# One feed-forward block of a group in front of its neighbour's first numerators, with strip-wise denominators, states and reciprocals, in a sandwich of linear attention and feed-forward

**Profile.** How to read it: one execution, slowest core, us unless ns; L and a number is a source line. 1 busy time by engine, 2 the same in 40 slices (tenths; PEclk the granted TensorE clock), 3 DMA queues, 4 the chain that set the end, 5 groups by cost and what they waited for, 6 DMA issues and landing times.

```text
span 207.8 us, 7974 instructions
## 1 busy us (share of the span) xinstructions
PE 188.1 (91%) x3320; PEld 136.5 (66%) x3320; DVE 158.2 (76%) x382; ACT 129.6 (62%) x306; POOL 116.0 (56%) x210
## 2 busy tenths in 40 slices
PE   5779999868999999999999999999999999998970
PEld 4635777644687657966687667765786658765870
DVE  6789896996698877978697959887797857958132
ACT  3568596377472996379664987199636961335740
POOL 7330550259154288348855487438935684586853
PEclk9999999997999999999999999999999999999998
DMA  4891000000000001000010001000010001000102
GB/s 133 199 277 52 3 6 3 3 0 3 0 5 3 3 0 55 3 3 2 3 54 3 0 3 55 0 3 3 13 42 5 3 3 50 5 3 3 50 9 92
DMA packets 8073, 6.01 MB, mean 29 GB/s; under 512 B 347, under 2 KB 7014, under 8 KB 8038
## 3 DMA queue, kind: packets, MB, share of 16 engines
q1 hardware_dynamic: 8016, 5.51, 9.6%
q10 hardware_dynamic: 22, 0.01, 0.0%
HBM read 3.41 MB, written 2.10 MB: 27 GB/s over the span
## 4 chain that ended last, share of the span: by engine, by line
PE 42%; ACT 21%; DVE 17%; issue 10%; POOL 7%; POOLq 0%; DVEq 0%; ACTq 0%
PE bank_a L1123 10%; PE bank_b L1111 4%; DVE sm L722 4%; ACT sq_scrap L585 4%; PE bank_c L1080 3%; ACT z L563 3%; PE bank_c L948 3%; PE bank_s L1038 3%; PE bank_o L1065 3%; PE bank_s L1032 3%; PE bank_o L1060 2%; PE bank_a L1007 2%; PE bank_c L984 2%; ACT hT L569 2%; PE bank_a L1111 2%
## 5 line engine op out<-in xcount | busy, mean ns | idle before, releaser
L722 DVE TENSOR_TENSOR sm<-bank_s,causal 128x1536 f32<-128x1536 f32 x32 | 55.9, 1747 | 6.6 <-PE bank_s L1038 6.6
L1123 PE MATMUL bank_a<-w2c,act_h 128*128 128x128 f32 x224 | 28.6, 281 | 0.8 <-ACT act_h L577 0.8
L1123 PEld LDWEIGHTS bank_a<-w2c,act_h 128*128 128x128 f32 x224 | 26.1, 191 | 4.8 <-DVE state L770 1.9
L421 POOL TENSOR_TENSOR qkcum<-qT,kcum 128x512 f32<-128x512 f32 x8 | 10.2, 1281 | 30.1 <-issue 17.8
L1038 PE MATMUL bank_s<-qm,kT 32*64 32x256 f32 x512 | 20.4, 374 | 0.0
L1065 PE MATMUL bank_o<-sm,vpad 128*32 128x64 f32 x1024 | 20.2, 219 | 0.0
L408 POOL TENSOR_SCALAR tr<-t,r_t,nb_t 128x128 f32<-128x128 f32 x32 | 17.4, 556 | 0.4 <-POOL nb_t L401 0.2
L1111 PE MATMUL bank_a<-hT,w1c 128*128 128x512 f32 x28 | 16.0, 656 | 1.7 <-ACT hT L569 1.7
L506 ACT ACTIVATE xnT<-bank_b 128x512 f32<-128x512 f32 x7 | 4.2, 597 | 21.3 <-PE bank_b L940 21.3
L577 ACT ACTIVATE act_h<-bank_b,b1c 128x512 f32<-128x512 f32 (+1 forms) x16 | 10.5, 659 | 11.0 <-PE bank_b L1111 11.0
L1111 PE MATMUL bank_b<-hT,w1c 128*128 128x512 f32 (+1 forms) x32 | 17.1, 618 | 0.0
(11 more groups left out here) (147 smaller groups left out, 459.6 us busy)
## 6 DMA issues: line engine op xcount, KB each, us to landing
y<-o_sb SPq DMA_DIRECT2D x7, 256.0 KB, 2.3
x_all<-L_attn_x SPq DMA_DIRECT2D x3, 256.0 KB, 2.8
q_sb<-L_ffn_fc_q SPq DMA_DIRECT2D x2, 256.0 KB, 4.6
s_row<-L_ffn_fc_scales SPq DMA_DIRECT2D x2, 256.0 KB, 7.2
y<-o_sb SPq DMA_DIRECT2D x2, 128.0 KB, 1.8
w_raw<-L_attn_Wk SPq DMA_DIRECT2D x1, 64.0 KB, 2.4
w_raw<-L_attn_Wq SPq DMA_DIRECT2D x1, 64.0 KB, 2.4
w_raw<-L_attn_Wv SPq DMA_DIRECT2D x1, 64.0 KB, 2.2
```

The costliest lines, as they stand in the source:

```text
L421: nc.gpsimd.tensor_tensor(qkcum[:], qT[G % 2][:], kcum[:], ALU.mult).then_inc(qkcum_ready, 1)
L722: nc.vector.tensor_tensor(sm[c % 2][:].rearrange("p g b q -> p g (b q)"), bank_s[:].rearrange("p (g j) q -> p g (j q)", g=QUADS)[:, :, 0:B ...
L1123: last = nc.tensor.matmul(fc2_bank(U)[:, tile(c)], act_h[:, i, tile(c)], w2c[:, i, :], start=i == 0, stop=i == FB - 1)
```

**Timings so far.**

- time, median of 3: 209.55 us (209.28 to 210.97)
- the profiled execution: 209.48 us, its span 207.8 us
- TensorE clock granted, mean: 0.987 of full
- TensorE busy: 188.1 us (91%), 3320 matmuls
- VectorE busy: 158.2 us (76%)
- ScalarE busy: 129.6 us (62%)
- GpSimd busy: 116.0 us (56%)
- chain that ended last: PE 42%, ACT 21%, DVE 17%, issue 10%, POOL 7%

**Computes.**

```
x = x + LN(attention(LN(x)))                  # x: 16 sequences x 256 tokens x 128 features, float32
x = x + LN(h + 0.5 * ffn(h)),  h = LN(x)

attention, 16 heads of 8, in chunks of 128 tokens:
  q, k = elu(LN(x) Wq' + bq) + 1, elu(LN(x) Wk' + bk) + 1;   v = LN(x) Wv' + bv
  num  = tril(q k') v + q S                   # S, z: sums over the chunks before
  den  = sum(q * (cumsum(k) + z))
  out  = (num / den) Wo' + bo
ffn: silu(LN(h)*gamma+beta @ w1 + b1) @ w2 + b2   # w1: 128x512, w2: 512x128, dequantised from int32
```

**Modification.** It does several things together:

- Denominators are made by products that write 32-partition strips (one for each tile), with `headsel8` as weights; their reciprocal has 128 columns. Eight small products (`widen_rden`, TensorE) spread it over the features into the unused columns of `bank_s`. The widening on ScalarE and the transposes into `bank_c` are gone. ScalarE copies `rdT` from `bank_s` behind the readings of k of the next step, and the third scores of a group wait for that copy.
- States, and the products of states and queries, are made in strips of 32 (four small products instead of one), the state in `bank_b` from group 1 on.
- In steps 2 to 6 the transposes of x, all of `fc2` and the k projection stand ahead of the first numerators, instead of around and behind them.
- The normalisation of x on ScalarE moves from the start of a step to a place between the third and the fourth SiLU; its statistics are taken one step earlier.
- In the set-up the zeroing of `vpad[1]` and the dequantisation of w1 leave VectorE, `setup_rows` leaves the front, and the order in the first group and step 1 is another.
- At the end, the output of group 6 on VectorE stands behind the last two residuals.

```diff
+        def state_part(G, b):
+            bank = bank_a if G == 0 else bank_b
+            return bank[:, 2 * D + b * JH * DH:2 * D + (b + 1) * JH * DH]
...
+            def setup_w1():
+                pool.wait_ge(q1_here, 32)
+                nc.gpsimd.tensor_scalar(w1[:], q1_sb[:], -128.0, 1.0, ALU.add, ALU.mult).then_inc(w1_step, 1)
+                pool.wait_ge(w1_step, 1)
+                nc.gpsimd.tensor_tensor(w1[:], w1[:], s1_row[:], ALU.mult).then_inc(w1_step, 1)
+                pool.wait_ge(w1_step, 2)
+                pool.wait_ge(cols_ready, 1)
+                nc.gpsimd.tensor_scalar(w1g[:], w1[:], cols[:, 3:4], 1.0, ALU.mult, ALU.mult).then_inc(w1g_ready, 1)
...
             scale_x(0)
+            masks()
             scale_x(1)
+            nc.gpsimd.memset(vpad[1][:, JH * STEP // 2:], 0.0).then_inc(zeros1_ready, 1)
+            setup_w1()
             products(0)
...
-            def widen_rden(G):
-                act.wait_ge(rden_ready, G + 1)
-                once(act, rdT_in_psum, G - 1)
-                nc.scalar.activation(rden_wide[:].rearrange("p t (h e) -> p (t h) e", e=DH),
-                                     rden[:, :, None].to_broadcast([P, TILES * H, DH]),
-                                     ACT.Copy).then_inc(rden_wide_ready, 1)
-
             def rdT_out(G):
                 act.wait_ge(rdT_in_psum, G + 1)
+                act.wait_ge(sm_ready, 4 if G == 0 else 4 * G + 2)
                 once(act, oT_ready, G - 2)
-                nc.scalar.activation(rdT[G % 2][:], bank_c[:], ACT.Copy).then_inc(rdT_ready, 1)
...
+            nc.scalar.activation(vpad[1][:, 0:JH * STEP // 2], ones[:, 0:1].to_broadcast([P, JH * STEP // 2]), ACT.Copy,
+                                 scale=0.0).then_inc(zeros1_ready, 1)
             act.wait_ge(bias_ready, 1)
             q_out(0)
             k_out(0)
+            act.wait_ge(headrow_in_psum, 1)
+            nc.scalar.activation(headrow[:], bank_s[:, 8, :], ACT.Copy, scale=0.5).then_inc(headrow_ready, 1)
...
             for n in range(1, LAST):
-                if n >= 2:
-                    normalise_x(n + 1)
                 xT_out(n + 1)
+                if n == 1:
+                    rdT_out(n)
                 k_out(n + 1)
                 if n >= 2:
-                    normalise_t(n - 1)
+                    rdT_out(n)
+                normalise_t(n - 1)
                 q_out(n + 1)
                 v_out(n + 1)
-                if n == 1:
-                    normalise_t(n - 1)
                 hT_out(n - 1)
-                qm_out(n + 1, 0, 0)
+                for j in range(2 if n == 1 else 1):
+                    qm_out(n + 1, j, 0)
                 use_silu()
                 silu(n - 1, 0)
                 silu(n - 1, 1)
                 if n >= 2:
                     squares_u(n - 2)
-                widen_rden(n + 1)
                 silu(n - 1, 2)
-                rdT_out(n + 1)
+                if n + 1 < LAST:
+                    normalise_x(n + 2)
                 silu(n - 1, 3)
                 ktok_out(n + 1)
                 if n + 1 < LAST:
                     use_exp()
 
+            rdT_out(LAST)
...
             def invert_den(G):
                 dve.wait_ge(den_in_psum, G + 1)
-                once(dve, rden_wide_ready, G - 1)
-                nc.vector.reciprocal(rden[:], bank_c[:, 0:TILES * H]).then_inc(rden_ready, 1)
+                once(dve, rdT_in_psum, G - 1)
+                nc.vector.reciprocal(rden[:], bank_c[:, 0:P]).then_inc(rden_ready, 1)
 
             def state_out(G):
                 dve.wait_ge(state_in_psum, G + 1)
                 fourth(dve, num_in_psum, G - 2, 3)
-                nc.vector.tensor_tensor(state[G % 2][:], bank_a[:, 2 * D:4 * D].rearrange("p (b f) -> p b f", b=2),
-                                        blockdiag[:, None, :].to_broadcast([P, 2, D]), ALU.mult).then_inc(state_ready, 1)
+                for b in range(2):
+                    last = nc.vector.tensor_tensor(state[G % 2][:, b, :].rearrange("p (g f) -> p g f", g=QUADS),
+                                                   state_part(G, b)[:, None, :].to_broadcast([P, QUADS, JH * DH]),
+                                                   blockdiag[:].rearrange("p (g f) -> p g f", g=QUADS), ALU.mult)
+                last.then_inc(state_ready, 1)
...
-            nc.vector.memset(vpad[1][:], 0.0).then_inc(zeros_ready, 1)
             dve.wait_ge(masks_ready, 1)
             nc.vector.tensor_copy(blockdiag[:].rearrange("p (h e) -> p h e", e=DH),
                                   headsel[:, :, None].to_broadcast([P, H, DH]))
+            nc.vector.tensor_copy(headsel8[:], headsel[:, None, :].to_broadcast([P, 2 * TILES, H])).then_inc(headsel8_ready, 1)
...
-            setup_w1()
             normalise_x(1)
-            setup_w1g()
             dve.wait_ge(bias_ready, 1)
             phi_q(0)
             spread_first()
             phi_k(0)
-            spread_q(0, 1)
+            spread_q(0, 1, 1)
             mask_scores(0, 0)
             cumulate_k(0)
             mask_scores(0, 1)
-            invert_den(0)
-            state_out(0)
             phi_k(1)
             phi_q(1)
+            state_out(0)
+            invert_den(0)
             mask_scores(0, 2)
             cumulate_k(1)
+            mask_scores(0, 3)
             stats_x(2)
-            mask_scores(0, 3)
+            invert_den(1)
+            scale_o(0)
+            mask_scores(1, 0)
             setup_b1()
-            invert_den(1)
-            mask_scores(1, 0)
-            scale_o(0)
             attention_out(0)
+            stats_a(0)
             state_out(1)
+            mask_scores(1, 1)
+            first_residual(0)
 
             for n in range(1, LAST):
                 if n >= 2:
                     stats_a(n - 1)
-                mask_scores(n, 1)
-                if n == 1:
-                    stats_a(n - 1)
-                if n >= 2:
+                    mask_scores(n, 1)
                     first_residual(n - 1)
+                    phi_k(n + 1)
                     second_residual(n - 2)
-                mask_scores(n, 2)
-                if n == 1:
-                    first_residual(n - 1)
-                phi_k(n + 1)
+                    mask_scores(n, 2)
+                else:
+                    mask_scores(n, 2)
+                    phi_k(n + 1)
                 cumulate_k(n + 1)
                 phi_q(n + 1)
                 mask_scores(n, 3)
-                spread_q(n + 1, 0)
+                spread_q(n + 1, 2 if n == 1 else 1, 0)
                 invert_den(n + 1)
+                if n == 1:
+                    stats_x(3)
                 mask_scores(n + 1, 0)
                 scale_o(n)
-                if n + 2 < NG:
-                    stats_x(n + 2)
+                if n + 3 < NG:
+                    stats_x(n + 3)
                 attention_out(n)
                 state_out(n + 1)
...
             second_residual(LAST - 1)
-            last_output(LAST - 1)
             second_residual(LAST)
             second_residual(LAST + 1)
+            last_output(LAST - 1)
             last_output(LAST)
...
+                if G >= 2:
+                    pe.wait_ge(state_ready, G)
...
                 for c in range(TILES):
-                    last = nc.tensor.matmul(bank_c[:, c * H:(c + 1) * H], qkcum[:, tile(c)], headsel[:],
-                                            start=True, stop=True)
+                    last = nc.tensor.matmul(bank_c[32 * c:32 * c + 32, 0:P], headsel8[:, 0:2, :].rearrange("p d h -> p (d h)"),
+                                            qkcum[:, tile(c)], start=True, stop=True)
                 last.then_inc(den_in_psum, 1)
 
-            def transpose_rden(G):
-                pe.wait_ge(rden_wide_ready, G + 1)
-                for c in range(TILES):
-                    last = nc.tensor.matmul(bank_c[:, tile(c)], rden_wide[:, c, :], ident[:],
-                                            start=True, stop=True, is_transpose=True)
+            def widen_rden(G):
+
+
+                pe.wait_ge(rden_ready, G + 1)
+                if G == 0:
+                    pe.wait_ge(headrow_ready, 1)
+                pe.wait_ge(sm_ready, 3 if G == 0 else 4 * G + 1)
+                banks = bank_s[:].rearrange("p (g j) q -> p g (j q)", g=QUADS)
+                for h in range(2):
+                    for c in range(TILES):
+                        rows = slice(32 * c, 32 * c + 32)
+                        last = nc.tensor.matmul(banks[h * HP:(h + 1) * HP, c, BLOCKS * HP:], headrow[rows, h * HP:(h + 1) * HP],
+                                                rden[rows, :], start=True, stop=True, tile_position=(32 * c, h * HP))
                 last.then_inc(rdT_in_psum, 1)
...
-                    v_rows = stagger(vpad[G % 2][:], 0, JH)[:, :, 2 * QUADS * b:2 * QUADS * b + QUADS, :]
-                    last = nc.tensor.matmul(bank_a[:, tile(2 + b)], ktok[:, b, :],
```

(120 more changed lines are left out.)

43 lines of the change are left out of this document (15 added, 28 removed).

**Estimate beforehand.** It took a middle step as a loop of ScalarE and TensorE, and the beginning as VectorE's chain. From 209.5 us it took 4.5 (beginning), 1 (middle steps) and 0.5 (end), giving 203.5 us, range 200 to 207.

**After the run.** The edit saved 3.6% of the run time.

The changed kernel takes 202.28 us (median of 4 runs, 201.22 to 202.86) where the kernel before takes 209.42 us (median of 4 runs beside it). The ratio is 0.964, with a 95% interval of 0.958 to 0.971: 7.1 us faster, 3.6%. Three of the four runs had a mean granted clock of 0.981 to 0.984 and took 202.21 to 202.86 us; the fourth had 0.998 and took 201.22 us.

What follows compares the result with a forecast made beforehand.

Steps and rivals of the forecast that it cites:

- The stall behind the k projection: Middle step: third scores wait for rdT behind both readings of k (1.3 and 0.6 us), 0.8 us filled; TensorE stalls 1.1 us.
- The middle step at 22.6 us: Loop of ScalarE and TensorE, 22.81 us before: forecast 22.6 us, 0.2 less, times five, is 1 us.
- The beginning at 4.5 us: Set-up, VectorE's chain: 1.79 us memset leaves, 0.77 us statistics and aggregation move behind the mask, first z earlier; 4.5 us gained.
- The end at 0.5 us: End of the kernel: last residuals no longer stand behind an output, but TensorE ends only just before; 0.5 us gained.
- The way to the other side: Half of q_exp's 2.6 us delay not paid back, 5 x 1.3 = 6.5 us more, beginning only 3.5: 212.5 us; slower 0.04.
- The delayed reading of q: Middle step, ScalarE: q_exp starts about 4.9 us after the k projection, where it was 2.3.

**Why the prediction was right in its time, and wrong in where the time came from.**

The main cause of the measured 7.1 us is that TensorE has less to do in each middle step: 20.77 us of work where it had 22.31, so 1.54 us less. The step itself fell by 0.91 us, from 22.81 to 21.90, because TensorE's waits in it grew from 0.5 to 1.1 us. TensorE is at work for 98% of the step before and 95% of it after, so its own work sets the step. The difference lies in three places. From the first feed-forward product to the state product it takes 1.35 us less (8.75 before, 95.19 to 103.94; 7.40 after, 115.72 to 123.12): the denominators take 0.36 us, where they took 0.9, and the transposes of the reciprocal (0.66 us) and a 0.3 us wait for ScalarE's widening are gone. From there to the end of the k projection, leaving out the first numerators and third scores that stood there, it takes about 0.55 us less. About 1.0 us is given back behind the k projection, in the wait for rdT, the copy of the spread reciprocal.

Single parts, put back alone. With full state products instead of strips of 32, TensorE had 21.35 us of work in a step of 22.47 us, and the kernel took 205.16 us. With the old path of the reciprocal (widened on ScalarE and transposed on TensorE) it had 21.59 us of work in a step of 22.06 us, and the kernel took 203.09 us. With the old order of TensorE's blocks on top of that it had 21.92 us in 22.42 us, and the kernel took 205.27 us. (The first and the last of these were measured beside 210.95 us for the kernel before, the other beside 209.42.) So the strips for the state (0.57 us a step) and the block order (0.36 us) carry more of the gain than the path of the reciprocal, the largest piece of the diff: it takes 0.82 us of work off TensorE, gives 0.66 us back as waiting, and is worth 0.16 us a step and 0.8 us in all. The three do not simply add up (1.09 against 0.91 us).

The predicted 203.5 us lies close to the measured 202.28 us. The sum was 4.5 us from the beginning, 1 us from the middle and 0.5 us from the end. Measured between the same pieces of work it is nothing, 5.5 us and 1.2 us. Two errors of about 4.5 us cancelled: that the time came out is luck.

- **The stall behind the k projection: right.** It was forecast at 1.1 us, from the readings of k and the copy of rdT (1.3 and 0.6 us) less the numerators (0.8 us). The trace has 1.92 us from the end of the projection to the scores, 0.8 of it filled. With the copy of rdT put ahead of the readings of k, a step took 20.80 us and the kernel 196.78 us: the wait was on the path in full.
- **The middle step at 22.6 us: mis-sized.** It took 21.90 us. The savings that the forecast listed were near: it took 0.6 us off the denominators (about 0.5 in the trace) and 0.4 off the state products (0.35). These two make 1.0 us, and not the 1.3 us that it gave for TensorE. The reading of q did start 4.9 us behind the k projection, and ScalarE was busy without a gap from there through the fourth SiLU, as forecast (90.73 to 100.87 us); it and TensorE were ready for the state product within 0.1 us of each other, TensorE last, 15.4 us behind the k projection (107.69 to 123.12). What the forecast put at nothing is what the block gains by its place: the second feed-forward product takes 3.57 us instead of two halves of 1.98 us, and the k projection behind it 0.88 instead of 1.07 us, together 0.58 us of the 0.7 us missed in each step. Four steps of 0.91 us are 3.6 us; the last one, in which nothing is given back behind the state product, brought 1.4 us more, and 0.5 us came before step 2, where the kernel before had its stretch of low clock.
- **The beginning at 4.5 us: wrong.** The first feed-forward product started at 48.38 us before and at 48.45 us after. Three things took the gain. First, the w1 arithmetic went from VectorE to GpSimd, and the two engines disturb each other: the phi of q (the VectorE operation that makes q out of ScalarE's readings) took 1.76 instead of 0.68 us beside it. With GpSimd's three operations moved behind its first product, the phi took 0.69 us, the first scores started at 14.14 instead of 15.68 us, the first feed-forward product 1.5 us earlier, and the kernel took 200.36 us. Second, after 1.92 us of idle TensorE the granted clock was 0.50 (1.2 GHz) from 16.3 to 19.2 us, and a k projection took 2.08 us; with only 0.55 us of idle time ahead, in the run just told, it took 1.12 us. But in that run a stretch at 0.50 came later (26.5 to 29.0 us, behind 1.47 us of idle time), and the kernel before has its low stretch just behind the first feed-forward product (48.4 to 52 us), so how much of the missing gain is the clock stays open. Third, the first z began at 44.2 us instead of 45.7, but on ScalarE the readings of q and v now stand between it and the copy of its transpose, which began at 47.81 us against 47.73 before. That third reading is from the traces alone; no run separated it.
- **The end at 0.5 us: mis-sized.** From the end of TensorE's work to the last output it took 3.6 us before (201.2 to 204.81) and takes 2.4 us after (195.8 to 198.17). The forecast saw that the last residuals no longer stand behind an output. It left out what follows for GpSimd: the first of the two is now done while TensorE still works, so that only one of the last two powers (0.70 us each) starts behind TensorE's end, where both did. This was read from the traces; the swap was not undone alone.
- **The way to the other side: it did not come from where I put it.** The delayed reading of q was paid back. What makes the time worse than before is taking the filling away: with the first numerators moved between the halves of the second feed-forward product, the kernel took 210.86 us. Its first two steps were 22.90 us, and the next two 24.46 and 24.45 us, where the granted clock fell to 0.63 and 0.58 behind a wait of 1.9 us. That is 1.1% above the kernel before.

The Trainium skill, "SBUF — State Buffer", section "Who interferes with whom", says that a VectorE instruction with two SBUF inputs contends with a GpSimd instruction that reads SBUF, at a shared pair of ports that is an exclusive lock, and that the order of issue decides which of them waits. The trace agrees: GpSimd's product ran from 11.91 to 13.29 us, and the phi of q that began at 12.07 ended at 13.83, about 0.54 us behind it; so with the phi of k that ended at 22.26 us, beside a product that ended at 21.71.

The Trainium skill, "TensorE: Matmul & The Clock Gate", section "HAM oscillation — how this bites in real kernels", tells of a kernel in which TensorE's waits for transfers let its clock fall, so that each next stretch of work starts at the low clock. The stretches at 0.50 and 0.63 behind idle times of 1.9 us agree with that; the steps with the same idle time and full clock show that not every such wait does so.

**What to carry to other kernels.**

When one engine is busy nine tenths of the span, follow its own work through a step and price a block at the place it will have: the 32 products took 3.57 us right behind the transposes, and 0.39 us more as two blocks of 16 behind scores and numerators. A wait inside a step is cheapest where other work of the same engine fills it, and a copy that another engine waits for belongs ahead of reads that come late anyway: here that single move was worth 5.5 us. Work moved from VectorE to GpSimd is only off the path if it does not run beside VectorE operations that are on it and read SBUF: those with two SBUF inputs lost most (1.1 us), but a normalisation of SBUF tiles lost 0.4 to 0.7 us too.

**What the runs showed of the hardware.**

- A GpSimd product of 1.3 to 1.4 us made a VectorE operation with two SBUF inputs that began just behind it last 1.76 to 1.78 us instead of 0.68 us. VectorE's masking, which reads one input from PSUM, kept its 1.75 us beside GpSimd. A normalisation of four 128x128 SBUF tiles on VectorE took 1.12 us alone, 1.53 us beside a GpSimd memset, and 1.82 us beside that and the start of the w1 arithmetic.
- Four strips of 32 partitions side by side: the state product of a group took 0.30 us as eight small products and 0.68 us as two of 128 columns.
- The same 16 products took 1.98 us behind scores or numerators and 1.79 us behind transposes or another such block.
- An idle time of 1.5 to 1.9 us on TensorE was followed by granted clocks of 0.50 to 0.63 over 2 to 5 us in some places and by full clock in others. One such fall cost a step about 1.55 us (24.46 against 22.90 us).
